# Bias and shift of a relative-position attention added on GpSimd, and a shorter layer norm on VectorE

## Time and profile before

| what | value |
|---|---|
| time, median of 3 runs | 1352.61 us (1352.15 to 1359.14) |
| profiled execution, its own time | 1357.71 us |
| its span | 1355.9 us |
| granted TensorE clock, mean over the span | 0.96 |
| busy over the span: TensorE, VectorE, ScalarE, GpSimd | 91%, 60%, 49%, 11% |
| stage 5's result operations at line 1412, first and last start | 1087.9 us, 1184.2 us |
| identity multiplication, line 2089 | 16 matmuls, median 379 ns |
| line 1412 (128x256, float32) | 8 operations, median 426 ns |

### The profile page before, as it was taken

One profiled execution on the slowest core, in us unless ns is written; L12 is line 12 of the kernel. 1 busy time (PEld: TensorE's weight loads), 2 busy tenths in 40 slices (PEclk: granted clock), 3 DMA queues, 4 the chain that ended last, 5 costly groups with the idle time before them and its releaser, 6 DMA issues.

```text
span 1355.9 us, 30159 instructions
## 1 busy us (share of the span) xinstructions
PE 1236.7 (91%) x12492; PEld 828.3 (61%) x12492; DVE 813.9 (60%) x1826; ACT 659.8 (49%) x1111; POOL 155.4 (11%) x181
## 2 busy tenths in 40 slices
PE   5996997899999999999999999999996799549997
PEld 2665676465656667666666666666665466426664
DVE  2443786556567677777767777776774488731111
ACT  2331233244256666766666666666773455212222
POOL 0000000000010100101001010100101122132222
PEclk9997998899999999999999999999998899759999
DMA  8677000100091000000000000000000655232220
GB/s 303 256 294 240 0 2 0 49 0 0 9 291 38 26 2 26 26 26 26 26 2 26 26 26 26 26 12 16 2 2 17 192 198 179 67 101 37 44 42 13
DMA packets 47039, 91.36 MB, mean 67 GB/s; under 512 B 7490, under 2 KB 38594, under 8 KB 43588
## 3 DMA queue, kind: packets, MB, share of 16 engines
q1 hardware_dynamic: 41572, 84.63, 19.0%
q0 software_dynamic: 4080, 4.22, 1.9%
q10 hardware_dynamic: 1264, 0.72, 0.2%
HBM read 70.19 MB, written 20.28 MB: 67 GB/s over the span
## 4 chain that ended last, share of the span: by engine, by line
PE 63%; issue 25%; DVE 4%; ACT 3%; DMA 2%; POOL 1%; SPq 1%; POOLq 0%; ACTq 0%; DVEq 0%
PE psA L1897 10%; PE psS L1884 8%; PE psC L1911 7%; PE psD L1845 6%; PE psS L2192 6%; PE psD L1852 6%; PE psB L1897 4%; PE psB L1839 2%; PE psC L2210 1%; PE psB L2210 1%; DMA rel_scratch<-relbuf 1%; ACT arena L831 1%; PE psD L1605 1%; SPq L390 1%; POOL moe_slots L626 1%
## 5 line engine op out<-in xcount | busy, mean ns | idle before, releaser
L1262 DVE TENSOR_SCALAR_CACHE_REDUCE arena<-psS 128x1604 f32<-128x1604 f32 x128 | 234.1, 1829 | 160.3 <-PE psS L1884 160.3
L824 ACT ACTIVATE arena<-arena,least 128x1604 f32<-128x1604 f32 x128 | 209.0, 1633 | 29.2 <-DVE arena L1262 29.2
L1897 PEld LDWEIGHTS psA<-ident,arena 128*128 128x128 f32 x1024 | 114.6, 141 | 98.2 <-issue 68.6
L1897 PE MATMUL psA<-ident,arena 128*128 128x128 f32 x1024 | 162.7, 281 | 6.6 <-ACT arena L831 5.8
L831 ACT ACTIVATE arena<-psA 128x512 f32<-128x512 f32 x128 | 76.5, 597 | 108.4 <-PE psA L1897 108.4
L1884 PE MATMUL psS<-relbuf,region 32*128 32x400 f32 (+1 forms) x1024 | 122.2, 546 | 0.6 <-ACT relbuf L812 0.6
L1911 PE MATMUL psC<-arena 128*32 128x128 f32 (+1 forms) x3328 | 115.5, 275 | 1.0 <-DVE cT L1286 1.0
L1897 PE MATMUL psB<-ident,arena 128*128 128x128 f32 (+1 forms) x640 | 112.7, 274 | 0.0
L1845 PE MATMUL psD<-region,x_wk 128*32 128x401 f32 x984 | 105.5, 500 | 0.8 <-DVE arena L1256 0.7
L818 ACT ACTIVATE relbuf<-psD,x_k 128x401 f32<-128x401 f32 x120 | 71.5, 596 | 66.9 <-PE psD L1845 66.9
L1852 PE MATMUL psD<-x_wv,region 128*128 128x256 f32 (+1 forms) x390 | 101.5, 380 | 0.0
(11 more groups left out here) (366 smaller groups left out, 1947.7 us busy)
## 6 DMA issues: line engine op xcount, KB each, us to landing
arena<-in_ctx SPq DMA_DIRECT2D x8, 1664.0 KB, 6.9
arena<-in_ctxT SPq DMA_DIRECT2D x8, 1601.0 KB, 10.1
arena<-in_L_ffn_w SPq DMA_DIRECT2D x8, 1536.0 KB, 6.4
region<-in_ctxT SPq DMA_DIRECT2D x16, 600.0 KB, 4.1
moe_slots<-region SPq DMA_DIRECT2D x1, 9159.0 KB, 34.8
rel_scratch<-relbuf SPq DMA_DIRECT2D x18, 256.0 KB, 2.0
relbuf<-rel_scratch SPq DMA_DIRECT2D x64, 64.0 KB, 1.9
region<-in_ctxT SPq DMA_DIRECT2D x16, 200.5 KB, 2.5
```

The source lines that it names most:

```text
L824: act.activation(p4[p % 2], p4[p % 2], ACT.Exp, bias=least4[:, p % 2:p % 2 + 1], scale=-1.0, accum_out=total4[:, j, p:p + 1]).then_inc(sem ...
L1262: ts(p4[p % 2].rearrange("p (r k) -> p r k", r=QTR), psS[:, :].rearrange("p (r k) -> p r k", r=QTR)[:, :, 0:WQ], -1.0, None, ALU.mult, ALU ...
L1897: ins = pe.transpose((psA, psB)[g % 2][0:KEYS4[k], i_ * P:(i_ + 1) * P], p4[p % 2][:, k * P:k * P + KEYS4[k]], ident[:])
```

```diff
@@ GpSimd, per tile t of stage 5
                 if t == EARLY6:
                     roots6(next(k), 0)
+                if t == 0:
+                    pool.wait_ge(sem("a5_bias"), 1)
+                pool.wait_ge(sem("xnT_ps"), N5 + t + 1)
+                pool.tensor_tensor(xn5[t % 4], xn5[t % 4], a5_rows[:, 0], ALU.add).then_inc(sem("a5_shifted"), 1)
+                pool.tensor_tensor(xt(t), xt(t), a5_rows[:, 2], ALU.add).then_inc(sem("a5_shifted"), 1)
@@ VectorE
             def sum5(t):
                 dve.wait_ge(sem("a5_y"), t + 1)
+                dve.wait_ge(sem("a5_shifted"), 2 * t + 1)
                 ch(tt(vnx[:], xn5[t % 4], psD[:, D:2 * D], ALU.add))
-                return spread(vnx[:], mv5, 1e-7)
+                k = spread(vnx[:], mv5, 1e-7)
+                ch(stt(out=vnx[:], in0=vnx[:], scalar=mv5[:, 0:1], in1=gain, op0=ALU.subtract, op1=ALU.mult))
+                return k
 
             def result(t, k):
                 dve.wait_ge(sem("rstd"), k + 1)
-                ch(ts(vnx[:], vnx[:], mv5[:, 0:1], rstd[:, 0:1], ALU.subtract, ALU.mult))
-                ch(tt(vnx[:], vnx[:], gain, ALU.mult))
-                ch(tt(vnx[:], vnx[:], shift, ALU.add))
-                tt(xt(t), xt(t), vnx[:], ALU.add).then_inc(sem("a5_done"), 1)
+                dve.wait_ge(sem("a5_shifted"), 2 * t + 2)
+                stt(out=xt(t), in0=vnx[:], scalar=rstd[:, 0:1], in1=xt(t), op0=ALU.mult, op1=ALU.add).then_inc(sem("a5_done"), 1)
@@ TensorE
             def result(t):
                 pe.wait_ge(sem("a5_oT"), t + 1)
                 if t:
                     pe.wait_ge(sem("a5_done"), t)
-                for c in range(KC):
-                    mm(psD[:, D:2 * D], oT[:, c, :], a5_w[:, 3, c, :], start=c == 0, stop=False)
-                mm(psD[:, D:2 * D], ident[:], a5_rows[:, 0], start=False, stop=True).then_inc(sem("a5_y"), 1)
+                into_out(psD[:, D:2 * D], [oT[:, c, :] for c in range(KC)], a5_w[:, 3]).then_inc(sem("a5_y"), 1)
...
-            pe.wait_ge(sem("a5_bias"), 1)
             for t in range(TILES):
                 tile(t)
```

More of the change, by code:

```diff
@@ L1369, in _ @@
             dve.wait_ge(sem("g_set"), 4)
-            borow, gain, shift = (a5_rows[:, n] for n in range(3))
+            borow, gain = (a5_rows[:, n] for n in range(2))
             dve.wait_ge(sem("a5_bvo"), 1)
```

## The result

The changed kernel takes 1350.41 us (median of 20 runs, 1347.06 to 1355.85); the kernel before, now also with 20 runs, takes 1354.91 us. The ratio is 0.9967 with a 95% interval of 0.9956 to 0.9978: 4.5 us faster, between 3.0 and 6.0.

A forecast was written before the change was run, and what follows sets the result against it. No engine is full; a two-tile loop of waits through VectorE's result bounds the attention. Loop 4.1 us plus tile 7's 1.38 and 0.75 make 6.3 us, less about 1 us: 1347.4 us, range 1343.5 to 1352.0.

The forecast's parts named there:

- The path: Relative-position attention: the chain of waits returns every 27.5 us, two tiles, passing through VectorE's result once.
- The loop's sum: Attention loop: four result operations become one, 1.38 us off each crossing; three crossings give 4.1 us.
- The moved operation: VectorE's operation moved into the sum runs while VectorE waits for the root or the table; should cost nothing.
- TensorE's 0.75 us: Identity multiplication removed: 0.75 us gained in tile 7; elsewhere it only loosens TensorE, which has about 0.7 us slack.
- tile 7: Last attention tile: tile 6's result on the chain, worth 1.38 us, with the identity multiplication ahead of it, 0.75 us.
- the 1 us taken off by feel: Deduction of about 1 us from the summed gain for what tile 7 does not pass on.
- The rival: GpSimd's additions hold VectorE in eight tiles: 8.7 us lost against 6.3 gained, ending near 1355 us; chance of slower 0.04.

The follow-up runs named there:

- the TensorE part alone: Changed kernel with VectorE's four result operations restored, shift included; GpSimd adds the output bias, no identity multiplication: 1355.86 us against 1355.43 us for the kernel before.
- the VectorE part alone: Changed kernel with TensorE adding the output bias by the identity multiplication again; result stays one operation: 1350.56 us against 1355.43 us for the kernel before.

## Why the prediction was nearly right, and where it missed

The main cause of the 4.5 us is that VectorE's result, which waits in program order behind the position table, became shorter. With that part alone, and the identity multiplication kept on TensorE, the kernel was 4.9 us faster than before (ratio 0.9958, 0.9944 to 0.9972); with the TensorE part alone it was no faster (1.0005, 0.9993 to 1.0017). Three additions of zeros, 1.38 us, put into the sum ahead of the table left the changed kernel as fast as it was (1348.34 us); the same three in the result behind the table brought it to 1358.51 us, 10 us later.

- **The path.** The prediction read from the chain of waits that a loop through VectorE, TensorE, ScalarE and the table's way through DRAM closes once in two tiles, so that 1.38 us off every tile's result are worth 0.69 us a tile. That held: the pitch of a tile (from one score maximum to the next, the mean of tiles 1 to 6) fell from 13.98 to 13.26 us, 0.72 us. Two tiles, from a table's transposition on VectorE to the next but one, took 27.50, 27.47 and 27.54 us before, from tiles 3, 4 and 5, and 26.36, 26.22 and 26.56 us after: 1.0 to 1.3 us less. From tile 2 it was 28.86 us before and 27.01 us after; in the latter one table's store took 2.52 us instead of 2.0, and why a store is at times longer is open.
- **The loop's sum.** Three crossings at 1.38 us were to give 4.1 us. From the score maximum of tile 1 to that of tile 7 the profiles show 84.45 us before and 80.76 us after, 3.7 us. It is not spread evenly: 2.3 us of it fall between tiles 1 and 3, 1.1 between 3 and 5, and 0.2 between 5 and 7.
- **The moved operation is free.** The subtraction of the mean and the gain were expected to hide in a wait. In the changed kernel VectorE still waits 1.45 to 3.04 us for each table from tile 2 on, and even three operations more, ahead of the table, cost nothing.
- **TensorE's 0.75 us.** The identity multiplication was expected only to loosen TensorE outside tile 7. That held. With it removed alone, TensorE's waits for VectorE from 1085 to 1145 us rose from 2.8 to 8.1 us, and the time stayed.
- **The step that failed: tile 7.** The prediction added 1.38 us for the result of tile 6 and 0.75 us for the multiplication ahead of it, because it took both to stand on the chain, and took off about 1 us by feel. Of the two only the multiplication was a piece of the chain of waits; the result of tile 6 was none. Nothing of the 2.1 us arrived: from the maximum of tile 7 to the reciprocal behind TensorE's weighted values it was 7.85 us before and 7.84 us after, and to the first scatter 19.41 and 19.80 us. Another path lasted longer there: from the score difference through ScalarE's exponentials and TensorE's transpositions to the weighted values. TensorE's timeline in tile 7, the transpositions before and after:

```profile
1167.48 0.63 PE L1704 MATMUL psA<-ident,region 128*128 128x128 f32 x4
```

```profile
1161.53 0.63 PE L1710 MATMUL psA<-ident,region 128*128 128x128 f32 x4 [1.13 <-ACT region L931]
```

  In both kernels they start 0.14 us after the exponentials end; without the identity multiplication TensorE only waits 1.13 us for them. VectorE's saved time became a wait for TensorE's weighted values too, 0.84 us before and 1.73 us after. VectorE's timeline in tile 7, before:

```profile
1169.68 0.42 DVE L1412 TENSOR_TENSOR xs<-xs,vnx 128x256 f32<-128x256 f32 x1
...
1171.62 0.26 DVE L1429 RECIPROCAL rsum<-psA 128x16 f32<-128x16 f32 x1 [0.84 <-PE psA L1715]
```

and after:

```profile
1162.37 0.89 DVE L1418 SCALAR_TENSOR_TENSOR xs<-vnx,rstd,xs 128x256 f32<-128x256 f32 x1 [0.49 <-DVE vnx L1411]
...
1165.66 0.26 DVE L1435 RECIPROCAL rsum<-psA 128x16 f32<-128x16 f32 x1 [1.73 <-PE psA L1721]
```

  The wait of 0.84 us stood in the trace before the change was made. The chain that was read ended its shown pieces there, ahead of the result of tile 6, in one of 13.91 us called "issue", which hid it. The 0.39 us more to the first scatter are VectorE's next wait for TensorE, 0.58 instead of 0.19 us, at a granted clock of 0.51 instead of 0.70 from the reciprocal to the scatter.
- **The size.** Forecast were 5.2 us less than 1352.61 us; measured are 4.5 us (3.0 to 6.0) less than 1354.91 us. The absolute time, 1350.41 us, lies 3.0 us above the 1347.4 us forecast, and 2.3 us of that are the median of the kernel before, which three runs had shown lower than twenty. That the forecast gain came within 0.7 us of the measured one is in part luck: of the 6.3 us added up, the loop's 4.1 gave 3.7 and tile 7's 2.1 nothing, and the 1 us taken off by feel made good half of the 2.1. The profiles do not place the rest of the measured gain.
- **The rival.** The way to a slower kernel was that GpSimd's additions hold VectorE. They took 0.72 us each where 0.54 us was estimated, but ran beside operations that read PSUM, and those kept their times. Without the additions at all the pitch was 13.27 us, the same as with them. In tile 7 they did meet the result of tile 6, which took 0.89 instead of 0.48 us, where VectorE had to wait for TensorE anyway.

## What to carry to other kernels

In this kernel an operation in a loop that spans two tiles was worth half its time a tile, and only where it stands behind the wait that closes the loop; ahead of that wait it was free as long as the wait was longer than the operation. Lengthening the loop could cost more than that: three more operations, 1.38 us, in the result of the kernel before raised the pitch by 1.8 us a tile. So before shortening a busy engine's work, look which wait follows and which precedes it, and move work across the wait first. Check the last tile separately, and follow a chain through any long piece that names no instruction before adding a term for it.

## What the runs showed of the hardware

A VectorE operation with two operands in SBUF took longer beside GpSimd's work in SBUF, and one whose large operand is in PSUM did not. In tile 5 of the changed kernel the result operation stood beside GpSimd's key blocks (the keys multiplied by the head mask, line 530):

```profile
1138.91 1.23 DVE L1418 SCALAR_TENSOR_TENSOR xs<-vnx,rstd,xs 128x256 f32<-128x256 f32 x1
```

It takes 0.47 to 0.48 us in the tiles in front of it, and the score difference, which reads PSUM and one small SBUF operand, kept its 1.22 us beside GpSimd's additions. The Trainium skill says in "SBUF — State Buffer", section "Who interferes with whom", that a VectorE instruction with two SBUF inputs contends with a GpSimd instruction that reads SBUF, and that one with at most one SBUF input, outside the two-port modes (in which it takes the ports that it shares with GpSimd), does not; this trace agrees, with 1.23 us against 0.48 us for the first and 1.22 us for the second. The number of operands alone does not decide: the scaling of a tile for the layer norm (line 1397) reads one large SBUF operand, and took 1.13 us beside the key blocks and 0.41 us away from them; no run here shows in which mode it ran.

A wait of TensorE could cost more than its length, through its clock. With three more operations in the result of the kernel before, TensorE waited 3.17 us; the granted clock over those 10 us was 0.84, and the next 24 matmuls took 4.7 us, where one tile on, after no such wait, they took 3.1 us. The last tile shows the clock's price too. Stretch table of the changed kernel, then of the kernel with the VectorE part alone:

```profile
1155.00:1165.00 10.00, 8.47 (x72) 6.32 (x65) 8.09 (x16) 4.12 (x9) 3.74 (x6) 0.79 0.01 2
```

```profile
1155.00:1165.00 10.00, 10.00 (x57) 8.94 (x56) 5.75 (x12) 3.99 (x9) 1.41 (x2) 0.50 0.00 0
```

In the second the clock stood at its lower level, 1.2 GHz, all through the stretch, after TensorE had been busy 5.31 of the 10 us ahead of it (6.33 in the changed kernel), and the maximum of tile 7 to the reciprocal took 10.79 us instead of 7.84 us. Three microseconds of a profile can lie in that alone, most of the gain, which is why the pitch of tiles 1 to 6 was read and not the end.
